# Row 0's layer-norm statistics one chunk earlier, and chunk 7's combine weights one block later

### Which function is being tuned?

```python
def _gate(x2d, gate_kernel, gate_bias):            # 16 experts, 4 groups, top 2 groups, top 4 experts
    scores = jax.nn.sigmoid(jnp.dot(x2d, gate_kernel))
    scores_for_choice = scores + gate_bias
    group_scores = scores_for_choice.reshape(n, N_GROUP, E // N_GROUP)
    group_sum = jnp.sum(jax.lax.top_k(group_scores, k=2)[0], axis=-1)
    group_idx = jax.lax.top_k(group_sum, k=TOPK_GROUP)[1]
    ...
    topk_weight, topk_idx = jax.lax.top_k(masked_scores, k=TOP_K)
    return topk_idx, SCALE * topk_weight / (jnp.sum(topk_weight, axis=-1, keepdims=True) + 1e-20)
...
g = jnp.einsum('nh,ehm->enm', x, w_gate)
u = jnp.einsum('nh,ehm->enm', x, w_up)
inter = jax.nn.silu(g) * u
y_e = jnp.einsum('enm,emh->enh', inter, w_down)
y = jnp.einsum('ne,enh->nh', combine, y_e)         # plus a shared expert
...
x = x + 0.5 * ffn(layernorm(x))
x = x + attention(layernorm(x))                    # 16 rows of 256 tokens, random-feature attention
x = x + 0.5 * ffn(layernorm(x))
```

### What does the change do?

Row 0's statistics move on VectorE from block 8 of chunk 5 to block 3 of chunk 5. GpSimd's `rstd_of` and `ln_apply` for row 0 move from block 0 of chunk 6 to blocks 4 and 6 of chunk 5, which is taken out of the loop for that. The transpose of row 0, its first qkv product, the copy of its transpose and its high part each come one block earlier in chunk 6. Row 1's statistics move from block 2 to block 6 of chunk 6, behind `qk_lo` and `v_copy`, and the low part of the random features from block 4 of chunk 6 to block 6 of chunk 7. The transpose of chunk 7's combine weights moves from block 6 to block 7 of chunk 6, behind the second qkv product of row 0, which stays there, and the copy that follows it from block 7 to block 8.

```diff
--- before.py
+++ after.py
@@ -296,6 +296,10 @@
 
             return 0 if f0 == 0 else CHUNKS - 2
 
+        def combine_block(f0, c):
+
+            return 7 if f0 == 0 and isinstance(c, int) and c == CHUNKS - 2 else 6
+
         def at(f0, c, j, chunk, block):
 
             return f0 == 0 and isinstance(c, int) and (c, j) == (chunk, block)
@@ -500,12 +504,13 @@
                             lo_part(n0 + (j - 1), j - 1)
                         elif prev:
                             lo_part(n0 - 1, BLOCKS - 1)
-                        if at(f0, c, j, CHUNKS - 2, 0):
+                        if at(f0, c, j, CHUNKS - 3, 4):
                             rstd_of(LN_ATT, 2)
+                        if at(f0, c, j, CHUNKS - 3, 6):
                             ln_apply(LN_ATT, 0, 2)
-                        if at(f0, c, j, CHUNKS - 2, 3):
+                        if at(f0, c, j, CHUNKS - 2, 7):
                             rstd_of(LN_ATT + 1, 2)
-                        if at(f0, c, j, CHUNKS - 2, 4):
+                        if at(f0, c, j, CHUNKS - 2, 8):
                             ln_apply(LN_ATT + 1, BT, 2)
                         if at(f0, c, j, CHUNKS - 1, 1):
                             stack_dup(0)
@@ -515,8 +520,9 @@
                             ln_apply(LN_ATT + 2, 2 * BT, 2)
 
                 chunk(0, False, True)
-                with pool.Fori(1, CHUNKS - 2) as c:
+                with pool.Fori(1, CHUNKS - 3) as c:
                     chunk(c, True, True)
+                chunk(CHUNKS - 3, True, True)
                 chunk(CHUNKS - 2, True, False)
                 chunk(CHUNKS - 1, True, False)
                 lo_part((f0 + CHUNKS) * BLOCKS - 1, BLOCKS - 1)
@@ -640,9 +646,9 @@
                             act.wait_ge(rf_loaded, 16 * 13)
                             copy(rf_r[:], rf_raw[:]).then_inc(rf_ready, 1)
                             copy(ident_r[:], ident[:]).then_inc(ident_r_ready, 1)
-                        if at(f0, c, j, CHUNKS - 2, 4):
+                        if at(f0, c, j, CHUNKS - 2, 3):
                             x_t_copy(0, T1)
-                        if at(f0, c, j, CHUNKS - 2, 6):
+                        if at(f0, c, j, CHUNKS - 2, 5):
                             qk_hi(0, 0)
                         if at(f0, c, j, CHUNKS - 1, 0):
                             qk_hi(0, 1)
@@ -677,7 +683,7 @@
                             ln_apply(c + (ln0 + 2), (c + 2) * CT, c + shift0(f0))
                         if j == 6 and nxt2:
                             scores(f + 2)
-                        if j == 7 and nxt:
+                        if j == combine_block(f0, c) + 1 and nxt:
                             weights_copy(f + 1)
                         if j >= 1:
                             hi_part(n0 + (j - 1), j - 1)
@@ -1034,11 +1040,9 @@
                             ln_stats(c + (3 + ln0), (c + 3) * CT, TILES)
                         if j == 0 and not prev and f0 > 0:
                             add_projection(ROWS - 1)
-                        if at(f0, c, j, CHUNKS - 3, 8):
+                        if at(f0, c, j, CHUNKS - 3, 3):
                             att_stats(0)
-                        if at(f0, c, j, CHUNKS - 2, 2):
-                            att_stats(1)
-                        if at(f0, c, j, CHUNKS - 2, 4):
+                        if at(f0, c, j, CHUNKS - 1, 6):
 
                             dve.wait_ge(const_step, ALL_CONSTS)
                             dve.wait_ge(rf_ready, 1)
@@ -1047,6 +1051,7 @@
                         if at(f0, c, j, CHUNKS - 2, 6):
                             qk_lo(0, 0)
                             v_copy(0, 0, 0)
+                            att_stats(1)
                         if at(f0, c, j, CHUNKS - 1, 0):
                             qk_lo(0, 1)
                             v_copy(0, 1, 0)
@@ -1366,11 +1371,11 @@
                             down(n0 + (j - 3), j + BLOCKS - 3)
                         if j == 8 and nxt2:
                             scores_to_tokens(f + 2)
-                        if at(f0, c, j, CHUNKS - 2, 2):
+                        if at(f0, c, j, CHUNKS - 2, 1):
 
                             pe.wait_ge(sfc_ready, CHUNKS)
                             transpose_x(LN_ATT, T1, 2)
-                        if at(f0, c, j, CHUNKS - 2, 4):
+                        if at(f0, c, j, CHUNKS - 2, 3):
 
                             pe.wait_ge(small_loaded, 16 * 4)
                             pe.wait_ge(xta_ready, 1)
@@ -1400,7 +1405,7 @@
 
                             pe.wait_ge(cwt_ready, f + 1)
                             transpose_y(f - 1)
-                        if j == 6 and nxt:
+                        if j == combine_block(f0, c) and nxt:
                             if prev:
 
                                 pe.wait_ge(ffn_x_done, f)
```

### What does the profiler show before the change?

The page is one execution under the profiler, slowest core; times in us unless marked ns, Lnnn a source line. Parts: engine busy times, 40 slices in busy tenths (PEclk is TensorE's granted clock), DMA queues, the critical chain, the costliest instruction groups (busy, mean ns, idle before and its releaser), DMA issues.

```text
span 517.4 us, 11534 instructions
## 1 busy us (share of the span) xinstructions
PE 482.6 (93%) x3088; PEld 369.0 (71%) x3088; DVE 397.2 (77%) x1193; ACT 382.6 (74%) x770; POOL 283.5 (55%) x318
## 2 busy tenths in 40 slices
PE   0699999999997999999999999888999999999995
PEld 0467787787785777676777777655778778778784
DVE  4586988988989566777777777678889898887863
ACT  4377877877864489989898989756787787786552
POOL 3566676766775562213132222737667677675563
PEclk9989999999998899999999999999999999999999
DMA  5085563471561700000000000007527446257261
GB/s 201 23 186 146 111 162 76 89 165 44 121 143 23 165 1 1 2 2 0 0 0 0 0 1 2 1 4 163 119 70 162 107 98 165 70 116 172 64 137 42
DMA packets 25600, 40.83 MB, mean 79 GB/s; under 512 B 3288, under 2 KB 8800, under 8 KB 25568
## 3 DMA queue, kind: packets, MB, share of 16 engines
q1 hardware_dynamic: 25136, 38.69, 32.1%
q10 hardware_dynamic: 432, 1.77, 0.9%
HBM read 37.83 MB, written 2.62 MB: 78 GB/s over the span
## 4 chain that ended last, share of the span: by engine, by line
PE 76%; DVE 8%; issue 6%; ACT 4%; POOL 3%; DMA 2%; POOLq 0%; SPq 0%; DVEq 0%; ACTq 0%
PE pG L1244 6%; PE pY L1244 5%; PE pG L1246 5%; PE pG L1245 5%; PE pY L1246 5%; PE pY L1245 5%; PE T L1459 4%; PE T L1444 4%; PE pG L1484 4%; PE pU L1244 3%; PE pU L1246 3%; PE pU L1245 3%; PE pU L1498 3%; PE pU L1520 3%; PE pG L1475 3%
## 5 line engine op out<-in xcount | busy, mean ns | idle before, releaser
L486 POOL TENSOR_TENSOR gated_lo<-gated,gated_hi 128x512 fp32r<-128x512 f32 x144 | 185.7, 1293 | 86.2 <-ACT gated_hi L572 85.8
L572 ACT ACTIVATE gated_hi<-gated 128x512 fp32r<-128x512 f32 x144 | 90.7, 630 | 69.3 <-DVE gated L994 68.5
L665 ACT ACTIVATE silu_g<-pG 128x512 f32<-128x512 f32 x128 | 75.6, 590 | 2.3 <-PE pG L1246 2.0
L988 DVE TENSOR_TENSOR pU<-pU,silu_g 128x512 f32<-128x512 f32 x80 | 55.9, 699 | 23.4 <-PE pU L1246 18.4
L1244 PE MATMUL pG<-x_hi,w_hi 128*128 (+1 forms) x144 | 65.4, 454 | 5.2 <-ACT silu_s L659 2.6
L994 DVE TENSOR_TENSOR gated<-pU,cw 128x512 f32<-128x512 f32 x80 | 55.3, 691 | 9.4 <-issue 3.3
L1244 PE MATMUL pY<-gated_hi,w_hi 128*128 128x512 f32 x144 | 57.5, 399 | 2.2 <-POOL gated_lo L486 2.0
L1246 PE MATMUL pG<-x_hi,w_lo 128*128 (+1 forms) x144 | 57.8, 401 | 0.0
L1245 PE MATMUL pG<-x_lo,w_hi 128*128 (+1 forms) x144 | 57.6, 400 | 0.0
L1246 PE MATMUL pY<-gated_hi,w_lo 128*128 128x512 f32 x144 | 56.7, 393 | 0.0
L1245 PE MATMUL pY<-gated_lo,w_hi 128*128 128x512 f32 x144 | 56.4, 392 | 0.0
(11 more groups left out here) (146 smaller groups left out, 1122.7 us busy)
## 6 DMA issues: line engine op xcount, KB each, us to landing
cw<-combine_rows SPq DMA_DIRECT2D x128, 256.0 KB, 5.5
X<-x_dram SPq DMA_DIRECT2D x8, 256.0 KB, 2.7
out_dram<-X SPq DMA_DIRECT2D x8, 256.0 KB, 2.1
exp_k<-wall_dram ACTq DMA_DIRECT2D x1, 576.0 KB, 5.2
silu_g<-wall_dram ACTq DMA_DIRECT2D x1, 576.0 KB, 6.7
gated<-wall_dram ACTq DMA_DIRECT2D x1, 576.0 KB, 8.0
combine_rows<-cwt SPq DMA_DIRECT2D x16, 32.0 KB, 1.8
wqkv_sb<-wqkv_dram SPq DMA_DIRECT2D x1, 192.0 KB, 6.9
```

Source lines behind the costliest of these rows:

```text
L486: nc.gpsimd.tensor_tensor(gated_lo[:, j % 3], gated[:, j % 3], gated_hi[:, j % 3].bitcast(F32), ALU.subtract).then_inc(gated_lo_done, 1)
L572: return nc.scalar.activation(o, i, ACT.Copy)
L665: nc.scalar.activation(silu_g[:, (j - 1) % 4], pG[:, j % 2], ACT.Silu).then_inc(silu_done, 1)
L988: tt(up, up, silu_g[:, (j - 1) % 4], ALU.mult).then_inc(s_used, 1)
```

### What were the times without the change?

| what | before |
|---|---|
| time, median of 3 runs (lowest to highest) | 516.81 us (516.75 to 517.7) |
| the profiled execution's own time, its span | 519.17 us, 517.4 us |
| busy share of the span: TensorE, VectorE, ScalarE, GpSimd | 93%, 77%, 74%, 55% |
| chain that ended last, by engine | PE 76%, DVE 8%, issue 6%, ACT 4%, POOL 3%, DMA 2% |
| VectorE's statistics of row 0 (after block 8 of chunk 5) | 147.41 to 148.30 us |
| VectorE's first 128x64 comparison in chunk 6, in chunk 5 | 1.35 us, 0.30 us |
| GpSimd's low-part subtraction beside the combine weights of chunk 6's end | 164.60 to 165.86 us |
| `v_copy` of row 0's first half ends | 167.84 us |
| DMA of the combine weights for chunk 7: first `cw` issue | 168.73 us |
| DMA of `cw`, issue to landing, least, median, most | 3.6, 5.5, 7.6 us |
| VectorE's first use of the new `cw` in chunk 7 | 178.26 us |

### What happened to the run time?

The edit saved 0.53% of the run time.

| | before | changed |
|---|---|---|
| time, median (lowest to highest, runs) | 516.75 us (515.68 to 519.01, 8) | 514.62 us (513.47 to 515.35, 8) |
| ratio with its 95% interval | | 0.9947 (0.9926 to 0.9968) |
| span of the profiled execution | 517.4 us | 512.9 us |
| own time of the profiled execution | 519.17 us | 514.75 us |
| idle of TensorE before chunk 5's, chunk 6's transpose of the weights | 0, 3.22 us | 0.34 us, 0 |

The change saves 0.53%, 2.1 us between the medians. Timed again beside 18 other runs of before (517.28 us), the changed kernel took 514.73 us, a ratio of 0.9941 (0.9918 to 0.9964). The two profiled spans differ by 4.5 us, more than the medians: the profiled execution of before was one of its slower ones (519.17 us against a median of 516.81).

What follows compares the result with a forecast made beforehand. Near the change TensorE was taken to set the pace, except while idle for chunk 7's combine weights. That spot's 6.1 us, less 0.7, 0.8 and 0.2, gave 4.4 us saved: 512.4 us, range 510.2 to 515.6.

Steps and rivals of the forecast that it cites:

- The idle that goes: Block 6 of chunk 6: TensorE idles 3.22 us until VectorE has made chunk 7's combine weights; this wait should go.
- The clock: Behind that idle, until 172 us: matmuls take 0.63 us instead of 0.39, about 2.9 us more, counted as saved.
- The new waits: Costs set against the saving: 0.7 us at the copy of v, 0.8 in chunk 5, 0.2 at chunk 7's spread weights.
- TensorE's wait for VectorE's copy of v: Row 0's second qkv product, now ahead of the transpose, needs the copy 2.1 us behind the weights; 0.7 us allowed.
- Chunk 5's combine weights: Row 0's statistics (0.9 us) now precede them: 0.4 us of TensorE idle, 1.3 with a collision; 0.8 taken.
- Chunk 7's weights, once a DMA had spread them over the partitions: They have less time, but VectorE has slack to catch up: 0.2 us lost.
- The collisions with GpSimd that went: With row 0's norm gone from GpSimd's chunk 6, one or two collisions of 1.1 us each should vanish.
- The later transpose: Transpose of chunk 7's weights asked for a block, 2.05 us, later, counted toward covering the 3.22 us idle.
- The way to a slower kernel: Waits of 1.3, 1.8 and 1.5 us plus two clock falls of 2.9: 10.4 against 6.1 us, 521 us; slower had 0.07.

### Why was the prediction right in its direction and too large in its sum?

The forecast was 512.4 us, 4.4 us less than before, in a range of 510.2 to 515.6. The kernel took 514.62 us beside 516.75, and 514.73 beside 517.28 in a second comparison: a gain of 2.1 to 3.1 us.

**The main cause.** Before, VectorE ended chunk 7's combine weights 3.2 us too late for TensorE, and TensorE's clock fell behind that idle. The change makes VectorE's list ahead of them shorter, and both go; of the gain the clock is about 1.7 us and the shorter waits 1.3 to 1.5. With only row 1's statistics and the random features' low part moved behind the weights (and GpSimd's work on row 1 with them), the weights' last step began 1.4 us sooner, the idle was 1.70 us, the clock stayed at full speed behind it, and the kernel took 514.74 us beside 517.92, a ratio of 0.9942 (0.9923 to 0.9961). The whole change has 0.9947 and 0.9941, so within the intervals this part is all of its gain. How the gain divides between the two moves was not tested.

**The idle that goes (3.2 us) was read rightly.** TensorE's trace of the changed kernel has no wait at the transpose of those weights: their last step starts 1.5 us sooner (163.12 against 164.63 us), and the transpose is asked for a block later.

**The clock was the mis-sized term.** The forecast counted 2.9 us for matmuls of 0.63 us instead of 0.39 behind the idle, read from one execution that took 519.17 us where the median was 516.81. For that execution it was about right: from chunk 5 to the end of the first FFN it took 2.7 us more than the same kernel with the idle filled by useless matmuls. In a second profile of the unchanged kernel the mean granted clock over the 14 us behind the idle (166 to 180 us) was 0.88 instead of 0.78, and the fall cost 1.55 us. With 13 such matmuls in the idle the clock was 1.00, and the kernel took 515.71 us beside 517.28, a ratio of 0.9967 (0.9948 to 0.9985): 1.7 us for the median, 0.8 to 2.7 by the interval. The Trainium skill, "TensorE: Matmul & The Clock Gate", section "What's actually happening", says that the throttled state is the default, that activity releases it, and that the two states are 1.2 and 2.4 GHz; in the trace of the kernel before the granted clock is 0.50 of full speed from 166.2 to 172.0 us, the lower of the two, which agrees.

**The new waits were put at 1.7 us and showed 1.2 us in the idle column.** TensorE's wait for VectorE's copy of v was 0.83 us (0.7 forecast). Chunk 5's combine weights, now behind row 0's statistics in VectorE's list, cost TensorE 0.34 us (0.8 forecast, which allowed for a collision with GpSimd that did not come). Chunk 7's weights, once a DMA had spread them over the partitions, came 0.67 us late for VectorE (0.2 us forecast for the kernel), and no idle of TensorE followed. Two readings in these terms were off: the copy of v ends 1.84 us behind the weights in the kernel before (167.84 against 166.00 us) and in the changed one, not 2.1; and chunk 5's wait with a collision comes to 0.4 + 1.1 = 1.5 us by the forecast's own prices, not 1.3.

**The collisions with GpSimd that went were worth nothing.** VectorE's operations on 128x64 elements take about 1.1 us longer when a GpSimd subtraction starts just ahead of them. It was forecast that one or two would vanish once row 0's norm had left GpSimd's chunk 6. Two did: VectorE's comparisons went from 1.35 and 1.34 us to 0.21 and 0.22. The third, at the weights' last step, stayed (1.40 us). The 2.2 us did not reach TensorE: VectorE waited instead, 0.34, 0.19, 0.57 and 0.17 us, mostly for TensorE's up products. With row 0's part undone the comparisons were long again (1.33 and 1.32), the weights' last step started at 163.02 us instead of 163.12, and the kernel took 514.43 us beside 517.92, ratio 0.9929 (0.9908 to 0.9950), no slower. The third collision does stand on TensorE's path: in the changed kernel VectorE waits for nothing from 160.93 us to the weights' last step, so the 1.1 us that the collision adds there (1.40 us beside 0.27 in chunk 5) are on the path to TensorE's remaining wait, which is 1.10 us with the transpose in its old block. That removing it would end this wait is an argument from the trace; no run took it away.

**The later transpose was not needed.** The forecast counted its 2.05 us, a block of TensorE's work, toward covering the idle. With it back in its old block the idle came at the transpose (1.10 us) instead of at the copy of v (0.83 us), and the kernel took 515.00 us beside 517.92, ratio 0.9940: the same. What follows a late engine in order is late too, so a later request for one of its results only shows the wait at the next.

**The way to a slower kernel did not happen.** The forecast's worst case had TensorE's clock fall twice behind the new waits; behind idles of 0.83, 1.10, 1.46 and 1.70 us in five traces it did not fall once.

What stays open: with the measured terms the sum is 3.2 + 1.7 - 1.2 = 3.7 us, still above the 2.1 to 3.1 us that the kernel gained. Counted from the kernel with the idle filled, by the ratios the shorter waits bring some 1.3 us (0.9967 to 0.9941), by the traced stretch 1.5 us, by the idles 2.0 us; the intervals are too wide to say more. How large the clock's fall at this place is in any one timed run can't be told from the times.

### What carries over to other kernels?

When one engine waits in the middle of a stretch that it otherwise fills, look at what stands in the late engine's list ahead of the awaited result and is not needed by then; moving that alone can be the whole gain. A cost read from one profiled execution is that execution's: set its time beside the median before it goes into a sum, above all a fall of the clock, and fill the idle with useless work to price the fall by itself. An operation freed from a collision pays only if its engine is late at that point afterwards too.

### What did the runs show of the hardware?

- The same idle of TensorE (3.22 and 3.15 us in two executions of one kernel, ended at 166.14 and 166.32 us) came with falls of different place and length. In the first the granted clock was 1.00 until 165.0 us and 0.50 from 165.5 us, while TensorE was still idle, until about 172 us. In the second it was 1.00 until 167.0 us, so the matmuls just behind the idle still ran at full speed, then half of it (matmuls of 0.63 us from 167.23 us on) until about 170.5 us.
- Useless matmuls during a wait of 3.2 us made the kernel 0.33% faster (0.15 to 0.52) than idling did.
- VectorE's 128x64 operations with both inputs in SBUF take 0.21 to 0.27 us alone and 1.30 to 1.40 us when a GpSimd subtraction of 1.3 us starts just ahead of them; one that began with some 0.2 us of a subtraction left took 0.33 us. The random features' low part, moved to chunk 7, took 1.31 us there instead of 0.51, beside two such subtractions, and no idle of TensorE followed.
